# Layer-norm scaling of four sets on ScalarE, inside the recurrent stage of a four-layer graph network

## The chip, the cores and the metric

The kernel runs on 8 cores of one Trainium2 chip. Each core computes 16 of the 128 graphs and no data passes between cores. The time is that of the slowest core, in microseconds (us); the figure compared is the median over several runs.

## The reference

The input is x of 128 graphs x 128 nodes x 128 features, and an adjacency of 0 and 1 per graph. Four layers follow, each behind a layer norm without gain (mean 0, variance 1 over the 128 features) and a relu, each added back to x:

```
def _layernorm(x, axis=-1, eps=1e-05):
    m = jnp.mean(x, axis=axis, keepdims=True)
    v = jnp.var(x, axis=axis, keepdims=True)
    return (x - m) / jnp.sqrt(v + eps)
...
h = jnp.maximum(_layernorm(x, axis=-1), 0.0)
x = x + _L0_gnn_ref(h, adj, ...)   # 3 steps of aggregation and a GRU cell
h = jnp.maximum(_layernorm(x, axis=-1), 0.0)
x = x + _L1_gnn_ref(h, adj, ...)   # additive attention, softmax over rows
h = jnp.maximum(_layernorm(x, axis=-1), 0.0)
x = x + _L2_gnn_ref(h, adj, ...)   # additive attention, softmax over columns
h = jnp.maximum(_layernorm(x, axis=-1), 0.0)
x = x + _L3_gnn_ref(h, adj, ...)   # transformer layer, 8 heads, feed-forward
```

One step of the first layer, with A = (adj != 0):

```
m = jnp.einsum('bnd,de->bne', h, weight[i])
aggr = jnp.einsum('bst,bsd->btd', A, m)
h = _gru_cell(aggr, h, w_ih, w_hh, b_ih, b_hh)
# r = sigmoid(i_r + h_r), z = sigmoid(i_z + h_z), n = tanh(i_n + r * h_n), h = (1 - z) * n + z * h
```

## The kernel before

**Tiling.** A core's 16 graphs are 4 sets of 4 graphs (G = 4). A tile of one set is 128 x 512: 128 partitions and 4 x 128 columns. Two streams (s = 0, 1) hold one set each, so two turns (t = 0, 1) take the four sets through the recurrent layer.

**The layer norms.** They are numbered i: 0 to 3 (from GRU = 0) for the sets ahead of the recurrent layer, 4 to 7 (from ROWS = 4) ahead of the row attention, then the column attention and the projection. For each i VectorE computes statistics (`statistics`, `aggregate`: norm_stats, norm_mv, norm_vareps), GpSimd the power -0.5 of the variance (`inverse_root`, norm_rstd), and VectorE scales, in `normalise` (L153): per graph one instruction (x - mean) * rstd on 128 x 128. The buffers norm_mv, norm_rstd and norm_z are double, by i % 2. TensorE turns the scaled set in `turn_z` (L163) to features on partitions, called by `to_features`, into bank C or D. ScalarE takes it out of there with a relu, as gru_first (`take_first`) or, for the attention, as hT (`take_h`).

**The recurrent stage.** ORDER lists its 12 steps (t, k, s), numbered c = (t * 3 + k) * 2 + s. Each engine runs through them in program order and waits on semaphores that count steps:

- VectorE, for step c: gru_rn, gru_arg, then side work, gru_kept, the low half of the aggregate of step c + 1 (`agg_low`), gru_state, and the split into two halves (`halve`) of the same stream's next step c + 2.
- The side work: `statistics` in (t, 0, 1) and (t, 1, 1), `aggregate` in (t, 1, 0) and (t, 2, 0), `normalise` in (t, 1, 1) and (t, 2, 1), i.e. in steps c = 3, 5, 9, 11 for i = 2, 3, 4, 5. Further, adjacency masks (`adjacency`), some weights in the first steps, and `result`, which adds a finished set's state to x.
- TensorE, for step c: turns the split halves; the products of the hidden state; the aggregation over the neighbours (agg_b, bank A or B); and, behind its wait for the copied aggregate, the products with Wc. `to_features(i)` for i = 2 and 4 stands in (0, 2, 1) and (1, 2, 1) behind the split's turning. `to_features(1)` and `to_features(3)` stand in steps 0 and 6, ahead of the wait for the copied aggregate:

```
            if (k, s) == (0, 0):
                to_features(t * STREAMS + 1)
            pe.wait_ge(agg_hi_ready, c + 1)
            product(r_b[s], w["Wc"][:, k], 0, agg[s], ALL[:2])
```

- ScalarE, for step c: the copy of the aggregate (L426), gru_r and gru_z (Sigmoid), the two copies of the next step's nodes (L417), gru_n (Tanh). After gru_z of step 11 it calls `take_next`, which takes hT of the first attention set, and only then computes gru_n.
- GpSimd, for step c: gru_zh = z * h and gru_keep = 1 - z, both needed ahead of gru_state and gru_kept.

**The attention's beginning.** After step 11 TensorE computes the first scores and Wh from hT (`a.score(0)`, `a.make_wh(0)`), then turns the last state (`g.to_nodes(3)`, L339), which waits for gru_state of step 11, and then turns set i = 5 (`g.to_features(5)`).

Of the kernel before, what the change touches and what calls it, by code (L numbers as in the profile page):

```python
# [5 lines left out]
ALU, ACT, AX = mybir.AluOpType, mybir.ActivationFunctionType, mybir.AxisListType  # L6
# [3 lines left out]
P = 128  # L10
CORES = 8
GRAPHS = 128 // CORES
G = 4
SETS = GRAPHS // G
STREAMS = 2
# [15 lines left out]
GRU, ROWS, COLS, PROJ = (stage * SETS for stage in range(4))  # L31
# [7 lines left out]
def after(engine, semaphore, count):  # L39

    if count > 0:
        engine.wait_ge(semaphore, count)
# [15 lines left out]
def graphs_of(ap, m):  # L58

    return ap[:, m * G:(m + 1) * G]  # L60


def columns_of(ap, m):
    return graphs_of(ap, m).rearrange("p g c -> p (g c)")


def graph(g):
    return slice(g * P, (g + 1) * P)
# [6 lines left out]
class Maker:  # L75
# [8 lines left out]
    def sb2(self, what, shape, dt=F32):  # L84
        return [self.sb(f"{what}{s}", shape, dt) for s in range(STREAMS)]
# [11 lines left out]
def make_norm(mk, kept=None, kept_from=None):  # L97

    norm = Parts()
    norm.kept, norm.kept_from = kept, kept_from  # L100
    norm.stats, norm.mv = mk.sb2("stats", [P, G, 6]), mk.sb2("mv", [P, G, 2])
    norm.vareps, norm.rstd, norm.z = mk.sb2("vareps", [P, G]), mk.sb2("rstd", [P, G]), mk.sb2("z", [P, NB])
    norm.mv_done, norm.var_ready, norm.rstd_ready = mk.sem("mv_done"), mk.sem("var_ready"), mk.sem("rstd_ready")
    norm.z_ready, norm.z_turned = mk.sem("z_ready"), mk.sem("z_turned")
    return norm


def is_kept(norm, i):
    return norm.kept is not None and i >= norm.kept_from


def z_of(norm, i):
    return columns_of(norm.kept, i - norm.kept_from) if is_kept(norm, i) else norm.z[i % 2][:]


def statistics(nc, norm, i, x):
    for g in range(G):
        nc.vector.bn_stats(norm.stats[i % 2][:, g, :], x[:, graph(g)])  # L118
# [12 lines left out]
def moments(nc, dve, norm, i, x):  # L131
    statistics(nc, norm, i, x)
    dve.drain()
    aggregate(nc, dve, norm, i)
# [11 lines left out]
def normalise(nc, dve, norm, i, x):  # L146

    s, z = i % 2, z_of(norm, i)
    if not is_kept(norm, i):
        after(dve, norm.z_turned, i - 1)  # L150
    dve.wait_ge(norm.rstd_ready, i + 1)
    for g in range(G):
        inst = nc.vector.tensor_scalar(z[:, graph(g)], x[:, graph(g)], norm.mv[s][:, g, 0:1],  # L153
                                       norm.rstd[s][:, g:g + 1], ALU.subtract, ALU.mult)
    inst.then_inc(norm.z_ready, 1)


# [124 lines left out]
def gated_graph(nc, mk, io, w, x_sb, adj, norm, wt, banks):  # L282
# [8 lines left out]
    r, z, keep, n = (sb2(k, [P, NB]) for k in ("r", "z", "keep", "n"))  # L291
    rn, arg, kept, zh = (sb2(k, [P, NB]) for k in ("rn", "arg", "kept", "zh"))
# [12 lines left out]
    ORDER = [(t, k, s) for t in range(TURNS) for k in range(STEPS) for s in range(STREAMS)]  # L305

    def number(t, k, s):
        return (t * STEPS + k) * STREAMS + s

    def following(t, k, s):  # L310
        c = number(t, k, s) + 1
        return ORDER[c] if c < len(ORDER) else None
# [94 lines left out]
    def scalar(act):  # L407
        def take_first(m):
            act.wait_ge(norm.z_turned, GRU + m + 1)
            if m >= STREAMS:  # L410
                act.wait_ge(zh_ready, number(m // 2 - 1, 0, m % 2) + 1)
            nc.scalar.activation(first[m % 2][:], r_b[m % 2][:], ACT.Relu).then_inc(first_ready, 1)

        def take_nodes(t, k, s):
            for part in range(2):
                act.wait_ge(nodes_mm, number(t, k, s) * 2 + part + 1)
                inst = nc.scalar.activation(nodes[s][:, part, :], turn_b[s][part], ACT.Copy)  # L417
            inst.then_inc(nodes_ready, 1)

        def run(take_next):  # L420
            take_first(0)
            take_nodes(0, 0, 0)
            for t, k, s in ORDER:
                c, then = number(t, k, s), following(t, k, s)
                act.wait_ge(agg_mm, c + 1)
                nc.scalar.activation(agg[s][:, 0, :], agg_b[s][:], ACT.Copy).then_inc(agg_hi_ready, 1)  # L426
                if (k, s) == (0, 0):
                    take_first(t * STREAMS + 1)
                act.wait_ge(r_mm, c + 1)
                nc.scalar.activation(r[s][:], r_b[s][:], ACT.Sigmoid, bias=w["b_rz"][:, 0:1],  # L430
                                     scale=1 / GATE_SCALE).then_inc(r_ready, 1)
                act.wait_ge(z_mm, c + 1)
                nc.scalar.activation(z[s][:], z_b[s][:], ACT.Sigmoid, bias=w["b_rz"][:, 1:2],  # L433
                                     scale=1 / GATE_SCALE).then_inc(z_ready, 1)
                if then:
                    take_nodes(*then)
                else:
                    take_next()
                act.wait_ge(arg_ready, c + 1)
                nc.scalar.activation(n[s][:], arg[s][:], ACT.Tanh, bias=w["b_in"][:],  # L440
                                     scale=1 / GATE_SCALE).then_inc(n_ready, 1)
                if (k, s) == (STEPS - 1, 0) and t < TURNS - 1:
                    take_first((t + 1) * STREAMS)

        parts = Parts()
        parts.run = run
        return parts

    def vector(dve):
# [35 lines left out]
        def run():  # L485
            moments(nc, dve, norm, GRU, x_of(GRU))
            wt.gate_weights(dve)
            normalise(nc, dve, norm, GRU, columns_of(x_sb, 0))
            moments(nc, dve, norm, GRU + 1, x_of(GRU + 1))
            halve(0, 0, 0)  # L490
            wt.gate_biases(dve)
            adjacency(0)
            wt.folded_gates(dve, 0)
            normalise(nc, dve, norm, GRU + 1, columns_of(x_sb, 1))
            agg_low(0, 0, 0)
            for l in range(1, STEPS):
                wt.folded_gates(dve, l)
            adjacency(1)
            halve(0, 0, 1)
            for t, k, s in ORDER:  # L500
                c, then = number(t, k, s), following(t, k, s)
                ahead = GRU + (t + 1) * STREAMS
                dve.wait_ge(r_ready, c + 1)
                nc.vector.scalar_tensor_tensor(out=rn[s][:], in0=hn_b[s][:], scalar=w["b_hn"][:], in1=r[s][:],  # L504
                                               op0=ALU.add, op1=ALU.mult).then_inc(rn_done, 1)
                dve.wait_ge(in_mm, c + 1)
                dve.wait_ge(rn_done, c + 1)
                nc.vector.tensor_tensor(arg[s][:], agg_b[s][:], rn[s][:], ALU.add).then_inc(arg_ready, 1)  # L508
                if k == 0 and s == 0 and t > 0:
                    result(t * STREAMS - 1)  # L510
                if k == STEPS - 1 and s == 1 and t < TURNS - 1:
                    result(t * STREAMS)
                if (k, s) in ((0, 1), (1, 1)):
                    statistics(nc, norm, ahead + k, x_of(ahead + k))
                if (k, s) in ((1, 0), (2, 0)):
                    aggregate(nc, dve, norm, ahead + k - 1)
                if (k, s) in ((1, 1), (2, 1)):
                    normalise(nc, dve, norm, ahead + k - 1, columns_of(x_sb, (ahead + k - 1) % SETS))
                if (t, k, s) == (0, 0, 0):
                    wt.other_weights(dve)  # L520
                if (t, k, s) == (0, 0, 1):
                    wt.score_weights(dve, r_b[0])
                if (t, k, s) == (0, 1, 0):
                    wt.hidden_weights(dve)
                if k == STEPS - 1 and t < TURNS - 1:
                    adjacency((t + 1) * STREAMS + s)
                dve.wait_ge(n_ready, c + 1)
                dve.wait_ge(keep_ready, c + 1)
                nc.vector.tensor_tensor(kept[s][:], keep[s][:], n[s][:], ALU.mult).then_inc(kept_done, 1)  # L529
                if then:  # L530
                    agg_low(*then)
                dve.wait_ge(zh_ready, c + 1)
                dve.wait_ge(kept_done, c + 1)
                nc.vector.tensor_tensor(state[s][:], kept[s][:], zh[s][:], ALU.add).then_inc(state_ready, 1)  # L534
                if k < STEPS - 1:
                    halve(t, k + 1, s)
                elif t < TURNS - 1:
                    halve(t + 1, 0, s)
# [1296 lines left out]
```

## Time and profile before

| | |
|---|---|
| median of 3 runs | 264.76 us (264.59 to 267.27) |
| the profiled execution | 263.2 us |
| its span on the slowest core (5) | 261.4 us |
| spans of the eight cores | 255.6 to 261.4 us |
| busy, share of the span | TensorE 83%, VectorE 78%, ScalarE 52%, GpSimd 34% |

The profiled execution is one run; its span is the time from the first to the last instruction on a core, and what is between 261.4 and 263.2 us lies around it. In the rows, PE is a matmul on TensorE, PEld its weight load, DVE is VectorE, ACT is ScalarE, POOL is GpSimd. L153 is line 153 of the kernel before. "out<-in" gives the tiles that an instruction writes and reads. A time in brackets is how long the engine was idle before it and what released it. The recurrent stage lasts from about 18 to 95 us.

### The profile page before, as it was taken

The numbers are of one execution on the slowest core, as the hardware profiler recorded it, in microseconds if no ns is written. First come the engines' busy times: TensorE is split into PE (matmuls) and PEld (weight loads), VectorE is DVE, ScalarE is ACT, GpSimd is POOL, SyncE is SP. The second block draws the span as 40 slices with busy tenths as digits, with TensorE's granted clock in tenths as the row PEclk, the third lists the DMA queues.
The fourth block names the chain that finished last, engine by engine and source line by source line (L and its number), as shares of the span: only waits on it lengthen the run. The fifth ranks groups of instructions, "written<-read, shape, count | busy, mean of one in ns | idle before, by whom it ended". The sixth has DMA issues, their size and how long they took to land.

```text
span 261.4 us, 4690 instructions; the slowest of 8 cores (255.6 to 261.4 us)
## 1 busy us (share of the span) xinstructions
PE 216.5 (83%) x1652; PEld 135.9 (52%) x1652; DVE 204.2 (78%) x599; ACT 135.0 (52%) x292; POOL 87.8 (34%) x89
## 2 busy tenths in 40 slices
PE   5489898889998867778789966699999999977780
PEld 1144544445443555657676543366666666773670
DVE  0577999998989795687999956387776487999983
ACT  1026655566565673888879951253435555422230
POOL 8110434332275841113111397000000053472641
PEclk9658999999999998999999999799999999997996
DMA  5989910000000000000000498863000000000111
GB/s 124 281 175 418 393 48 0 3 0 1 3 1 0 0 3 0 0 3 3 1 0 3 142 240 208 139 186 60 3 3 3 4 3 3 0 3 38 43 41 41
DMA packets 8216, 17.09 MB, mean 65 GB/s; under 512 B 1280, under 2 KB 4608, under 8 KB 8064
## 3 DMA queue, kind: packets, MB, share of 16 engines
q1 hardware_dynamic: 7760, 14.75, 20.1%
q10 hardware_dynamic: 432, 2.04, 2.9%
q8 instruction: 13, 0.21, 0.4%
q14 instruction: 11, 0.09, 0.1%
HBM read 7.28 MB, written 4.19 MB: 44 GB/s over the span
## 4 chain that ended last, share of the span: by engine, by line
PE 31%; DVE 30%; DMA 12%; issue 11%; ACT 9%; SPq 2%; POOL 2%; DVEq 1%; POOLq 0%; ACTq 0%
DMA adj<-in_adj 6%; DMA k_scratch<-proj_k 4%; DVE ffn_xo L1542 4%; DVE norm_z L153 3%; ACT att_probs L733 3%; DVE gru_rn L504 3%; DVE gru_state L534 3%; DVE gru_split L462 2%; PE bankH L1192 2%; DVE gru_kept L529 2%; PE bankF L1182 2%; DMA k<-k_scratch 2%; PE bankG L1182 2%; SPq L964 2%; DVE gru_split L460 1%
## 5 line engine op out<-in xcount | busy, mean ns | idle before, releaser
L142 POOL TENSOR_TENSOR norm_rstd<-norm_vareps,minus_half 128x4 f32<-128x4 f32 x16 | 16.3, 1018 | 52.6 <-DVE norm_vareps L128 52.6
L142 POOL TENSOR_TENSOR ffn_norm_rstd<-ffn_norm_vareps,minus_half 128x4 f32<-128x4 f32 x4 | 4.1, 1032 | 53.5 <-DVE ffn_norm_vareps L128 53.5
L118 DVE BATCH_NORM_STATS2 norm_stats<-x_sb 128x6 f32<-128x128 f32 x64 | 13.9, 280 | 9.4 <-DMA x_sb<-in_x 9.1
L551 POOL TENSOR_TENSOR gru_zh<-gru_z,gru_state 128x512 f32<-128x512 f32 x8 | 10.2, 1270 | 21.3 <-ACT gru_z L433 21.3
L1234 DVE TENSOR_REDUCE attn_top<-bankA 128x4 f32<-128x512 f32 x16 | 11.0, 685 | 8.0 <-PE bankA L1132 7.6
L1234 DVE TENSOR_REDUCE attn_top<-bankB 128x4 f32<-128x512 f32 x16 | 11.0, 686 | 5.0 <-PE bankB L1132 4.9
L153 DVE TENSOR_SCALAR norm_z<-x_sb,norm_mv,norm_rstd 128x128 f32<-128x128 f32 x48 | 14.2, 359 | 0.8 <-POOL norm_rstd L142 0.7
L551 POOL TENSOR_TENSOR gru_zh<-gru_z,gru_first 128x512 f32<-128x512 f32 x4 | 5.1, 1268 | 22.9 <-ACT gru_z L433 22.9
L1542 DVE SCALAR_TENSOR_TENSOR ffn_xo<-ffn_centred,ffn_rstd,ffn_lifted 128x128 f32<-128x128 f32 x16 | 11.6, 776 | 1.2 <-DVE ffn_centred L1529 1.2
L1126 PE MATMUL bankA<-barred,minus_ident 128*128 128x512 bf16 x16 | 6.3, 396 | 5.9 <-DMA k<-k_scratch 5.1
L440 ACT ACTIVATE gru_n<-gru_arg,b_in 128x512 f32<-128x512 f32 x12 | 8.7, 722 | 3.1 <-DVE gru_arg L508 3.0
L1212 ACT ACTIVATE attn_probs<-bankE 128x512 f32<-128x512 f32 x10 | 6.0, 597 | 8.3 <-PE bankE L1132 8.3
L1459 ACT ACTIVATE ffn_hidden<-bankC,pack 128x512 f32<-128x512 f32 x4 | 2.7, 687 | 14.3 <-PE bankC L1410 14.3
L1212 ACT ACTIVATE attn_probs<-bankD 128x512 f32<-128x512 f32 x11 | 6.6, 597 | 6.9 <-PE bankD L1132 6.9
L1212 ACT ACTIVATE attn_probs<-bankC 128x512 f32<-128x512 f32 x11 | 6.6, 597 | 6.3 <-PE bankC L1132 6.3
L1435 PE MATMUL bankG<-pack,ffn_hidden 128*128 128x128 f32 x80 | 9.8, 275 | 0.0
L1435 PEld LDWEIGHTS bankG<-pack,ffn_hidden 128*128 128x128 f32 x80 | 9.6, 192 | 0.2
L430 ACT ACTIVATE gru_r<-bankD,b_rz 128x512 f32<-128x512 f32 x6 | 4.1, 688 | 10.6 <-PE bankD L344 10.6
L529 DVE TENSOR_TENSOR gru_kept<-gru_keep,gru_n 128x512 f32<-128x512 f32 x12 | 8.2, 687 | 1.5 <-ACT gru_n L440 1.2
L1353 POOL TENSOR_TENSOR ffn_rstd<-ffn_vareps,minus_half 128x4 f32<-128x4 f32 (+1 forms) x5 | 4.5, 907 | 14.1 <-DVE ffn_vareps L1523 14.1
L430 ACT ACTIVATE gru_r<-bankC,b_rz 128x512 f32<-128x512 f32 x6 | 4.1, 688 | 9.2 <-PE bankC L344 9.2
L534 DVE TENSOR_TENSOR gru_state<-gru_kept,gru_zh 128x512 f32<-128x512 f32 x12 | 8.3, 692 | 0.1
(336 smaller groups left out, 699.2 us busy)
## 6 DMA issues: line engine op xcount, KB each, us to landing
q<-q SPq DMA_DIRECT2D x7, 512.0 KB, 17.7
k<-k SPq DMA_DIRECT2D x3, 512.0 KB, 16.3
q_scratch<-proj_q SPq DMA_DIRECT2D x4, 384.0 KB, 4.0
k_scratch<-proj_k SPq DMA_DIRECT2D x4, 384.0 KB, 4.4
q<-q_scratch SPq DMA_DIRECT2D x8, 192.0 KB, 4.6
k<-k_scratch SPq DMA_DIRECT2D x8, 192.0 KB, 4.7
pack<-in_pack ACTq DMA_DIRECT2D x1, 1030.5 KB, 12.0
x_sb<-in_x SPq DMA_DIRECT2D x4, 256.0 KB, 14.1
```

The source lines that it names most:

```text
L118: nc.vector.bn_stats(norm.stats[i % 2][:, g, :], x[:, graph(g)])
L142: nc.gpsimd.tensor_tensor(norm.rstd[s][:], norm.vareps[s][:], w["minus_half"][:], ALU.pow).then_inc(norm.rstd_ready, 1)
L153: inst = nc.vector.tensor_scalar(z[:, graph(g)], x[:, graph(g)], norm.mv[s][:, g, 0:1], norm.rstd[s][:, g:g + 1], ALU.subtract, ALU.mult)
L440: nc.scalar.activation(n[s][:], arg[s][:], ACT.Tanh, bias=w["b_in"][:], scale=1 / GATE_SCALE).then_inc(n_ready, 1)
L529: nc.vector.tensor_tensor(kept[s][:], keep[s][:], n[s][:], ALU.mult).then_inc(kept_done, 1)
L534: nc.vector.tensor_tensor(state[s][:], kept[s][:], zh[s][:], ALU.add).then_inc(state_ready, 1)
L551: nc.gpsimd.tensor_tensor(zh[s][:], z[s][:], h_of(k, s)[:], ALU.mult).then_inc(zh_ready, 1)
L1182: inst = nc.tensor.matmul(o_b[go % 2][32 * j:32 * j + HD + 1, par * P:(par + 1) * P], v[:, go, 2 * j + par, :], probs[n % RING][:, graph(j ...
L1212: nc.scalar.activation(probs[n % RING][:], s2_b[n % RING][:], ACT.Exp).then_inc(probs_ready, 1)
L1234: nc.vector.reduce_max(out, s1_b[u % 2][:].rearrange("p (a n) -> p a n", a=PAIRS), AX.X).then_inc(top_ready, 1)
L1435: inst = nc.tensor.matmul(out_bank(f, g)[:, graph(g)], hidden[s][:, b, graph(g)], w["Wff2_T"][:, b, :], start=first and b == 0 and g == gr ...
L1542: inst = nc.vector.scalar_tensor_tensor(out=xo[s][:, graph(g)], in0=centred2[s][:, graph(g)], scalar=rstd2[s][:, g:g + 1], in1=lifted[s][: ...
```

## The change

In steps 3, 5, 9 and 11, `normalise` on VectorE is replaced by `shift`: one VectorE instruction that makes -mean * rstd for the four graphs of the set (tile norm_less, 128 x 4). The scaling itself becomes `scale` on ScalarE: four activations Identity(rstd * x + less), with scale and bias read per partition, each on 128 x 128. ScalarE runs it directly behind its copy of the aggregate of the next step: set i = 2 in step 4, i = 3 in step 6 and i = 4 in step 10. Set i = 5 has no following step; it is scaled behind gru_z of step 11, ahead of `take_next` and gru_n. `scale` waits for `shift`, for the buffer of norm_z and for the scaling of the set before. The next scaling on VectorE (i = 6) waits for that of i = 5, so that the counts of norm.z_ready stay in order. `by_scalar` is defined and not used.

```
+    if kept is not None:
+        norm.less, norm.less_ready = mk.sb2("less", [P, G]), mk.sem("less_ready")
...
     dve.wait_ge(norm.rstd_ready, i + 1)
+    if i == ROWS + STREAMS:
+        dve.wait_ge(norm.z_ready, i)
...
+def shift(nc, dve, norm, i):
+
+    s = i % 2
+    dve.wait_ge(norm.rstd_ready, i + 1)
+    nc.vector.scalar_tensor_tensor(out=norm.less[s][:], in0=norm.mv[s][:, :, 0], scalar=-1.0, in1=norm.rstd[s][:],
+                                   op0=ALU.mult, op1=ALU.mult).then_inc(norm.less_ready, 1)
+
+
+def scale(nc, act, norm, i, x):
+
+    s, z = i % 2, z_of(norm, i)
+    act.wait_ge(norm.z_turned, i - 1)
+    act.wait_ge(norm.z_ready, i)
+    act.wait_ge(norm.less_ready, i - GRU - STREAMS + 1)
+    for g in range(G):
+        inst = nc.scalar.activation(z[:, graph(g)], x[:, graph(g)], ACT.Identity, bias=norm.less[s][:, g:g + 1],
+                                    scale=norm.rstd[s][:, g:g + 1])
     inst.then_inc(norm.z_ready, 1)
...
+        def scale_after(c):
+            t, k, s = ORDER[c]
+            if c >= 0 and k > 0 and s == 1:
+                i = GRU + (t + 1) * STREAMS + k - 1
+                scale(nc, act, norm, i, columns_of(x_sb, i % SETS))
+
...
                 nc.scalar.activation(agg[s][:, 0, :], agg_b[s][:], ACT.Copy).then_inc(agg_hi_ready, 1)
+                scale_after(c - 1)
                 if (k, s) == (0, 0):
...
                 else:
+                    scale_after(c)
                     take_next()
...
                 if (k, s) in ((1, 1), (2, 1)):
-                    normalise(nc, dve, norm, ahead + k - 1, columns_of(x_sb, (ahead + k - 1) % SETS))
+                    shift(nc, dve, norm, ahead + k - 1)
```

## Rows read from the trace of the kernel before

**Rows 1.** The list of cores: span, mean granted TensorE clock.

```profile
core 0: 255.7 us, clock 0.980
...
core 5: 261.4 us, clock 0.947
```

**Rows 2.** Busy us (instructions) by stretch, core 5; then clock, DMA share, GB/s.

```profile
80.00:90.00 10.00, 9.04 (x61) 4.76 (x62) 8.85 (x24) 5.27 (x9) 7.24 (x7) 1.00 0.00 0
```

**Rows 3.** Chain that ended last, core 5: start us, us, what.

```profile
81.02 1.08 DVE norm_z L153 x4
```

**Rows 4.** Timeline of steps 7 and 9: start, us, [idle before, releaser].

```profile
67.43 0.75 DVE L504 SCALAR_TENSOR_TENSOR gru_rn<-bankH,b_hn,gru_r 128x512 f32<-128x512 f32 x1
...
70.01 0.69 DVE L529 TENSOR_TENSOR gru_kept<-gru_keep,gru_n 128x512 f32<-128x512 f32 x1 [0.25 <-POOL gru_keep L552]
...
73.01 0.75 DVE L504 SCALAR_TENSOR_TENSOR gru_rn<-bankG,b_hn,gru_r 128x512 f32<-128x512 f32 x1
...
78.70 0.74 DVE L504 SCALAR_TENSOR_TENSOR gru_rn<-bankH,b_hn,gru_r 128x512 f32<-128x512 f32 x1
...
80.94 1.17 DVE L153 TENSOR_SCALAR norm_z<-x_sb,norm_mv,norm_rstd 128x128 f32<-128x128 f32 x4
...
82.03 0.68 DVE L529 TENSOR_TENSOR gru_kept<-gru_keep,gru_n 128x512 f32<-128x512 f32 x1
...
85.01 0.74 DVE L504 SCALAR_TENSOR_TENSOR gru_rn<-bankG,b_hn,gru_r 128x512 f32<-128x512 f32 x1
```

**Rows 5.** Timeline of ScalarE, step 10.

```profile
80.91 0.58 ACT L426 ACTIVATE gru_agg<-bankA 128x512 f16<-128x512 f32 x1
...
83.79 0.69 ACT L430 ACTIVATE gru_r<-bankC,b_rz 128x512 f32<-128x512 f32 x1 [2.30 <-PE bankC L344]
```

**Rows 6.** Timeline of step 6, three engines.

```profile
57.91 0.60 ACT L426 ACTIVATE gru_agg<-bankA 128x512 f16<-128x512 f32 x1 [0.59 <-PE bankA L372]
...
58.79 0.57 PEld L163 LDWEIGHTS bankD<-ident,norm_z 128*128 128x128 f32 x4
...
61.45 0.75 DVE L504 SCALAR_TENSOR_TENSOR gru_rn<-bankG,b_hn,gru_r 128x512 f32<-128x512 f32 x1
```

**Rows 7.** Timeline of step 11 and the attention's first slot.

```profile
90.21 0.75 DVE L504 SCALAR_TENSOR_TENSOR gru_rn<-bankH,b_hn,gru_r 128x512 f32<-128x512 f32 x1 [0.86 <-ACT gru_r L430]
...
90.65 0.60 ACT L704 ACTIVATE hT<-bankC 128x512 f32<-128x512 f32 x1
...
91.39 1.10 PE L617 MATMUL bankC<-hT,W1a_all 128*128 128x512 f32 x2 [0.64 <-ACT hT L704]
...
91.67 1.93 DVE L153 TENSOR_SCALAR norm_z<-x_sb,norm_mv,norm_rstd 128x128 f32<-128x128 f32 x4
...
92.98 0.61 PE L645 MATMUL bankG<-pack,hT 128*128 128x130 f32 x4
...
93.53 0.68 DVE L529 TENSOR_TENSOR gru_kept<-gru_keep,gru_n 128x512 f32<-128x512 f32 x1
...
95.05 0.66 PE L339 MATMUL bankB<-ident,gru_state 128*128 128x128 f32 x4 [1.46 <-DVE gru_state L534]
```

**Rows 8.** Single lines' instructions, core 5: ns min/median/max, first and last start us.

```profile
L128 DVE TENSOR_SCALAR norm_vareps<-norm_mv x16: 170/171/457, 10.5 to 148.7; 128x4 f32<-128x4 f32 x16
...
L733 ACT ACTIVATE att_probs<-att_probsT,att_bias x16: 386/389/394, 121.3 to 138.8; 128x128 f32<-128x128 f32 x16
...
L1453 ACT ACTIVATE ffn_yT<-bankA,pack x2: 777/778/778, 213.2 to 231.9; 128x512 f32<-128x512 f32 x2
...
L700 ACT ACT_TABLE_LOAD  x1: 1283/1283/1283, 92.5 to 92.5; - x1
```

**Rows 9.** Timeline of ScalarE: four activations with one operand per partition.

```profile
107.47 1.14 ACT L748 ACTIVATE att_new<-bankA,att_inv 128x128 f32<-128x128 f32 x4
```

**Rows 10.** Busy us by stretch, core 5 and then core 0.

```profile
97.00:98.00 1.00, 1.00 (x5) 1.00 (x6) 0.97 (x5) 1.00 (x8) 0.00 (x0) 0.50 0.00 0
...
96.00:98.00 2.00, 1.31 (x11) 1.00 (x10) 1.62 (x5) 0.60 (x1) 0.96 (x1) 1.00 0.00 0
```

More of the change, by code:

```diff
@@ L154, in normalise, with by_scalar @@
                                        norm.rstd[s][:, g:g + 1], ALU.subtract, ALU.mult)
+    inst.then_inc(norm.z_ready, 1)
+def by_scalar(i):
+    return GRU + STREAMS <= i < ROWS + STREAMS
+def shift(nc, dve, norm, i):
[11 more added lines that the diff above has]
+                                    scale=norm.rstd[s][:, g:g + 1])
     inst.then_inc(norm.z_ready, 1)
```

## The prediction

> **What bounds the kernel now.** I read the list of cores first. The slowest core, 5, took 261.4 us at a granted clock of 0.947 and core 0 took 255.7 us at 0.980 [rows 1]. The profiled execution took 263.2 us, so 1.8 us lie around its span. The median of the three runs is 264.76 us, 1.56 us above that execution. I make the sum against 263.2 us and add 1.56 us at the end.
>
> Next is the table of busy times by stretch. In 80 to 90 us, inside the recurrent stage, VectorE is busy for 8.85 of 10 us, TensorE for 9.04 and ScalarE for 5.27 [rows 2]. Here one looks for an engine with room, and ScalarE has it. The chain of work that ended last shows that a scaling stands on it: the four norm_z instructions of step 9 hold 1.08 us of it [rows 3]. So work taken from VectorE in that place should be gained.
>
> The timeline prices it. The recurrent stage has 12 steps c = 0 to 11 in ORDER, two streams in turn. The step pitch is the distance between two gru_rn starts. Step 7 holds only statistics as side work and takes 73.01 - 67.43 = 5.58 us, of which VectorE waits 0.25 us for GpSimd's gru_keep. Step 9 holds statistics and a scaling and takes 85.01 - 78.70 = 6.31 us [rows 4]. The four scalings stand in steps 3, 5, 9 and 11 (sets i = 2, 3, 4, 5).
>
> **The change, part by part.**
>
> *Taken from VectorE:* four instructions per set, in step 9 a group of 1.17 us that moves what follows by 82.03 - 80.94 = 1.09 us [rows 4]. *Added to VectorE:* one `shift` of 128x4. The trace has no such instruction; the nearest is norm_vareps, also 128x4, at 0.17 us in the middle and 0.46 us at most [rows 8]. I take 0.2 us, since most are at the low end. Steps 3 and 9 then fall from 6.3 us towards the 5.58 us of step 7, whose 0.25 us wait the shift can fill: 0.73 to 0.92 us, taken as 0.8 us each. **Steps 3 and 9: -1.6 us** (-1.2 if a shift takes 0.46 us, -1.8 at best).
>
> *Added to ScalarE:* four ACTIVATE of 128x128 per set, with a bias and a scale read per partition. No row has this form. Its nearest rows: with one such operand from PSUM four take 1.14 us together [rows 9], and one from SBUF takes 0.39 us [rows 8]. What a second operand costs shows at 128x512: gru_agg without any takes 0.58 us, gru_r with one 0.69 us, ffn_yT with two 0.78 us [rows 5, 8]. So one of the new instructions takes about 0.39 + 0.09 = 0.48 us. Neighbours overlap by 0.1 us (four of some 0.38 us fill 1.14 us, not 1.5 us [rows 9]), so four take 3 x 0.38 + 0.48 = 1.6 us. The bounds are 1.1 us (the row of one operand) and 1.9 us (no overlap).
>
> *Where that lies free:* the scalings of sets 2 and 4 follow the aggregate's copy of steps 4 and 10. In step 10 this copy ends at 80.91 + 0.58 = 81.49 us and gru_r starts at 83.79 us after 2.30 us of idle time [rows 5]. With the 0.8 us gained, gru_r is due at 83.0 us, and the scaling ends at 83.1 us. What is next late is gru_rn at 85.01 us [rows 4], which has 0.5 us of slack behind gru_r's end at 84.48 us, so the 0.1 us costs nothing. At 1.9 us for a scaling the slack of 0.5 us would still about cover it. **Steps 4 and 10: 0.**
>
> *Where it isn't free, first place:* set 3 is scaled by VectorE in step 5, but by ScalarE only behind the copy of step 6. TensorE's queue in step 6 holds the turning of that set (bank D) ahead of its wait for the copy, and so ahead of the products with Wc. Before, it starts at 58.79 us, as soon as TensorE comes to it, while the copy runs from 57.91 to 58.51 us. The step's gru_rn starts at 61.45 us, 2.66 us after the turning [rows 6]. After, ScalarE starts the scaling about 58.4 us (neighbours overlap by 0.1 us) and ends at 60.0 us; the turning starts at 60.1 us. Queued behind it: the products with Wc, gru_r, gru_first and the split of step 7, which VectorE must have done before its gru_rn. All of them keep their distance to the turning, so gru_rn of step 6 comes 1.3 us later. That VectorE was rid of its scaling in step 5 gives nothing, as it waits. **Step 6: +1.3 us** (+0.8 to +1.6).
>
> *Second place:* in step 11 set 5 is scaled on ScalarE ahead of the attention's hT and of gru_n. The scaling needs the shift, which comes behind gru_arg. Before, hT starts at 90.65 us, VectorE's scaling at 91.67 us for 1.93 us, with gru_n beside it, and gru_kept at 93.53 us; TensorE turns the last state at 95.05 us [rows 7]. After: shift done at 91.9 us, scaling 91.95 to 93.5 us, hT to 94.1 us, gru_n from 94.0 to 94.7 us, gru_kept at 94.75 us, which is +1.2 us although VectorE lost 1.93 us of work. TensorE is later in the same way: score and Wh start 0.74 us behind hT's start and take 2.2 us (91.39 us to 92.98 + 0.61 us) [rows 7], so with hT at 93.5 us they end at about 96.3 us instead of 93.6 us, and the last state is turned at 96.3 us, +1.25 us. **Step 11: +1.25 us** (+0.8 to +1.6). The attention that follows starts from that transposed state and from hT of the next set, so I let it shift as a whole.
>
> **The sum:** -1.6 + 0 + 1.3 + 1.25 = +0.95 us, rounded to +0.9 us: 264.1 us for an execution like the profiled one, and 264.1 + 1.56 = 265.7 us for the median. With both ends of the costs: -1.8 + 0.8 + 0.8 = -0.2 us and -1.2 + 1.6 + 1.6 = +2.0 us, or 264.6 to 266.8 us.
>
> The Trainium skill, page "ScalarE: Activation LUTs", section "Rules for kernel authors", says that adds and multiplies belong on VectorE, not on ScalarE. By engine time alone that would price this change at 4 x (1.6 - 1.1) = +2 us, 266.8 us. This trace agrees on the order of the two prices but not that each set pays it: two of the four lie in idle time.
>
> **Rivals.**
>
> *The handover absorbs its delay.* The attention's head might have slack behind hT, so that step 11 costs nothing. For it: ScalarE and TensorE both have idle time around 94 us. Against: the last state is turned only when TensorE has finished score and Wh. It gives -1.6 + 1.3 = -0.3 us: 264.4 us. Chance 0.17.
>
> *Both delays vanish and all four places gain:* 4 x -0.8 = -3.2 us, 261.6 us, faster. It requires that TensorE isn't held by set 3's turning, against the order of its queue. Chance 0.04.
>
> *The clock, on the slower side.* On core 5 the granted clock was 0.50 (1.2 of 2.4 GHz) in 97 to 98 us, after TensorE had idled around 94 us; on core 0 it stayed at 1.00 there [rows 10]. After the change TensorE idles from the end of step 11's products until hT at 94.1 us, longer than now. If the clock then falls ahead of score and Wh, their 2.2 us become 4.4 us: 265.7 + 2.2 = 267.9 us. It decides once the slowest core is at 1.2 GHz before score(0), and the present fall a little later stays. Chance 0.15.
>
> *A table load.* If Identity needed another table than Sigmoid and Tanh, each scaling would add two loads of 1.28 us [rows 8], of which at least steps 6 and 11 would pay: 4 x 1.28 = 5.1 us, 270.8 us and more. Against it: the trace's three loads stand at the first Relu, the first Sigmoid and the first Exp, and the kernel's Identity later adds none. Chance 0.02. By the Trainium skill, page "ScalarE: Activation LUTs", section "Table sets: the hidden batching unit", identity is in every set, which would rule this out; no row shows it beside Sigmoid.
>
> **How the numbers follow.** The forecast has the remaining chance of 0.62. About 1% (2.6 us) is what a measurement of this kernel can tell from no change. The range takes the bounds of the costs, the absorbed handover and the clock's case: 263.9 to 267.9 us. Faster by over 1% (below 262.1 us) has 0.05: the fourfold gain and a little for chance. Slower by over 1% (above 267.4 us) has 0.15: most of the clock's case and the table load. Within 1% has 0.80.
>
> **What would show it.** In the changed profile, steps 3 and 9 should be 5.4 to 5.7 us long, with no norm_z on VectorE there. Each group of four Identity on ScalarE should take about 1.6 us, those of steps 4 and 10 with gru_r directly behind. In step 6 TensorE should idle 1 to 1.5 us until the scaling is done, with bank D's turning first, and VectorE should wait there for gru_first or gru_r. In step 11 gru_kept should start about 4.5 us after gru_rn instead of 93.53 - 90.21 = 3.3 us, with hT about 2.8 us later against gru_rn than before. The forecast is wrong if a scaling takes far from 1.6 us, if the products with Wc don't wait for it, if the attention's first slots swallow the delay, or if the clock falls elsewhere.

## The result and the profile after

| | before | after |
|---|---|---|
| median | 264.9 us (4 runs) | 269.05 us (4 runs, 267.77 to 270.04) |
| ratio to before | 1 | 1.0143, 95% interval 1.0101 to 1.0186 |
| profiled execution | 263.2 us | 268.64 us |
| its span on the slowest core | 261.4 us (core 5) | 266.8 us (core 4) |

The kernel became slower by 1.0 to 1.9%, 4.1 us between the medians, where 265.7 us in a range of 263.9 to 267.9 us was forecast. (The four runs before are the three named above and one more.) The same kernel was timed again beside the experiments: 267.07 us against 265.69 us, ratio 1.0086 (1.0047 to 1.0126). The ratios here and below leave out executions in which the cores of one die ran slower than the others; the medians hold them.

The list of cores after the change (span, mean granted clock), to be laid beside [rows 1]:

```profile
core 0: 265.2 us, clock 0.942
...
core 4: 266.8 us, clock 0.968
...
core 7: 257.3 us, clock 0.978
```

The spans of the eight cores lie 10 us apart, and the slowest core changes from run to run (4, 3, 1 and 7 in the four runs after), so two spans alone tell little. I cut each core's execution at marks that both kernels have, and compare the mean of the eight cores of one profiled execution of each:

| stretch | before | after | after, again |
|---|---|---|---|
| start, up to gru_rn of step 1 | 29.3 | 30.6 | 30.6 |
| recurrent stretch, gru_rn of step 1 to gru_rn of step 11 | 59.35 | 58.97 | 58.97 |
| handover, gru_rn of step 11 to the first att_x_pos | 17.4 | 20.0 | 20.1 |
| from there to the end | 152.3 | 153.2 | 152.9 |
| cores with a granted clock of 0.50 in the handover | 3 | 7 | 8 |

The recurrent stretch is the same within 0.1 us on all eight cores of one kernel. The handover takes few values: 16.76 us before on the five cores without a low clock, 18.35 to 18.43 us on the three with one. The start and the stretch to the end differ by several us between cores that run the same code. So the change shows in two lines: -0.4 us in the recurrent stretch and +2.6 us in the handover, together +2.2 us or a ratio of 1.0085. The rest of the first ratio, some 1.6 us, can only stand in the two lines in which the code wasn't changed. The ratio of the repetition, 1.0086, leaves nothing for it, although its one profiled execution again had a start of 30.6 us: in the profiled executions of the experiments, whose code is the same up to that mark, the start lies anywhere between 28.7 and 31.5 us.

**Where ScalarE's room went.** Busy times from 80 to 90 us on core 4 after, against [rows 2]:

```profile
80.00:90.00 10.00, 9.26 (x67) 4.71 (x66) 9.04 (x23) 8.50 (x16) 8.01 (x7) 1.00 0.00 1
```

ScalarE is busy for 8.50 of 10 us instead of 5.27 us. VectorE isn't less busy in this stretch (9.04 us): the steps have moved closer together.

**Steps 9 and 10**, where the plan works (timeline on core 4, to be laid beside [rows 4, 5]):

```profile
81.26 0.75 DVE L541 SCALAR_TENSOR_TENSOR gru_rn<-bankH,b_hn,gru_r 128x512 f32<-128x512 f32 x1
...
82.48 0.69 DVE L545 TENSOR_TENSOR gru_arg<-bankB,gru_rn 128x512 f32<-128x512 f32 x1 [0.47 <-DVE gru_rn L541]
...
83.84 0.57 ACT L461 ACTIVATE gru_agg<-bankA 128x512 f16<-128x512 f32 x1
...
83.87 0.21 DVE L171 SCALAR_TENSOR_TENSOR norm_less<-norm_mv,norm_rstd 128x4 f32<-128x4 f32 x1
...
84.00 0.68 DVE L566 TENSOR_TENSOR gru_kept<-gru_keep,gru_n 128x512 f32<-128x512 f32 x1
...
84.31 1.64 ACT L182 ACTIVATE norm_z<-x_sb,norm_less,norm_rstd 128x128 f32<-128x128 f32 x4
...
85.86 0.67 ACT L466 ACTIVATE gru_r<-bankC,b_rz 128x512 f32<-128x512 f32 x1
...
86.98 0.75 DVE L541 SCALAR_TENSOR_TENSOR gru_rn<-bankG,b_hn,gru_r 128x512 f32<-128x512 f32 x1
```

The shift (L171) takes 0.21 us, gru_kept follows at once, the copy of the aggregate and the scaling (L182, four in 1.64 us) run beside VectorE, and gru_r follows the scaling without a gap. Step 9 takes 86.98 - 81.26 = 5.72 us instead of 6.31 us.

**Step 6**, where TensorE's queue holds the turning of set 3 ahead of the products with Wc (timeline on core 4, beside [rows 6]):

```profile
59.34 0.60 ACT L461 ACTIVATE gru_agg<-bankA 128x512 f16<-128x512 f32 x1 [0.58 <-PE bankA L401]
...
59.84 1.64 ACT L182 ACTIVATE norm_z<-x_sb,norm_less,norm_rstd 128x128 f32<-128x128 f32 x4
...
61.58 0.42 PEld L192 LDWEIGHTS bankD<-ident,norm_z 128*128 128x128 f32 x4 [1.48 <-issue]
...
61.62 0.63 PE L192 MATMUL bankD<-ident,norm_z 128*128 128x128 f32 x4 [1.01 <-ACT norm_z L182]
...
62.28 0.60 ACT L441 ACTIVATE gru_first<-bankD 128x512 f32<-128x512 f32 x1 [0.81 <-PE bankD L192]
...
62.91 0.43 DVE L497 CAST gru_split<-gru_first 128x512 f16<-128x512 f32 x1 [1.65 <-ACT gru_first L441]
```

The scaling starts 0.50 us behind the copy's start, and bank D's weight load waits for its end. It starts 2.24 us behind the copy's start instead of 0.88 us (58.79 - 57.91). VectorE's split, at 62.91 us, waits for gru_first.

**Step 11 and the handover** (timeline on core 4, beside [rows 7]; L741 is hT, L477 gru_n, L566 gru_kept, L654 the first score, L682 Wh, L368 the turning of the last state):

```profile
92.19 0.75 DVE L541 SCALAR_TENSOR_TENSOR gru_rn<-bankH,b_hn,gru_r 128x512 f32<-128x512 f32 x1 [0.81 <-ACT gru_r L466]
...
93.65 0.45 DVE L171 SCALAR_TENSOR_TENSOR norm_less<-norm_mv,norm_rstd 128x4 f32<-128x4 f32 x1
...
94.22 1.65 ACT L182 ACTIVATE norm_z<-x_sb,norm_less,norm_rstd 128x128 f32<-128x128 f32 x4 [1.48 <-DVE norm_less L171]
...
95.77 0.57 ACT L741 ACTIVATE hT<-bankC 128x512 f32<-128x512 f32 x1
...
96.25 0.71 ACT L477 ACTIVATE gru_n<-gru_arg,b_in 128x512 f32<-128x512 f32 x1
...
96.49 2.04 PE L654 MATMUL bankC<-hT,W1a_all 128*128 128x512 f32 x2 [3.76 <-ACT hT L741]
...
96.99 0.69 DVE L566 TENSOR_TENSOR gru_kept<-gru_keep,gru_n 128x512 f32<-128x512 f32 x1 [2.89 <-ACT gru_n L477]
...
99.62 0.68 PE L682 MATMUL bankG<-pack,hT 128*128 128x130 f32 x4
...
100.13 0.60 PE L368 MATMUL bankB<-ident,gru_state 128*128 128x128 f32 x4
```

From gru_rn on: the shift ends at +1.91 us, hT starts at +3.58 us (before +0.44 us), gru_kept at +4.80 us (before +3.32 us), the last state is turned at +7.94 us (before +4.84 us). The first score's two matmuls take 2.04 us, where before they took 1.10 us [rows 7]. The chain that ended last runs through this place on ScalarE and TensorE (start us, us, what), where before it held norm_z and gru_kept of VectorE:

```profile
93.74 0.38 DVE norm_less L171
...
94.22 1.65 ACT norm_z L182 x4
...
95.86 0.49 ACT hT L741
...
96.49 2.04 PE bankC L654 x2
```

The granted clock says why the matmuls take twice as long. Two stretches of core 4, and then the same stretch on core 0, the one core of that execution whose clock stayed up (the column before the last two is the clock; its level 0.50 is 1.2 GHz, 1.00 is 2.4 GHz):

```profile
97.00:98.00 1.00, 1.00 (x2) 0.15 (x1) 0.90 (x2) 1.00 (x1) 0.00 (x0) 0.50 0.00 0
...
98.00:99.00 1.00, 1.00 (x4) 0.58 (x3) 0.48 (x2) 0.46 (x2) 0.00 (x0) 0.50 0.00 0
...
97.00:98.00 1.00, 0.95 (x7) 0.64 (x6) 0.90 (x2) 1.00 (x1) 0.00 (x0) 1.00 0.00 0
```

On core 0 the last state is turned at +6.34 us, on core 4 at +7.94 us. The fall doesn't come at the same place on all cores: on five of the eight the first score's two matmuls took 2.0 us, on cores 0, 6 and 7 they took 1.10 us, and on 6 and 7 the clock fell only as they ended, for Wh. Before, the clock stayed at 1.00 until the last state was turned on every core, and on three cores (1, 3 and 5) it fell behind that, about where Wh of the second set starts; [rows 10] shows core 5.

Last, the durations of the two new lines (ns min/median/max, first and last start):

```profile
L171 DVE SCALAR_TENSOR_TENSOR norm_less<-norm_mv,norm_rstd x4: 146/204/449, 47.8 to 93.7; 128x4 f32<-128x4 f32 x4
...
L182 ACT ACTIVATE norm_z<-x_sb,norm_less,norm_rstd x16: 477/480/492, 48.2 to 95.4; 128x128 f32<-128x128 f32 x16
```

### The profile page after: what moved, and what is told of

It reads as the page before. It is cut to its first block, busy times and chain, and to the rows that moved or that the text cites. A ratio compares the mean times of both kernels' runs of the same rounds, so it can differ in the third digit from the quotient of the medians.

```text
span 266.8 us, 4694 instructions; the slowest of 8 cores (257.3 to 266.8 us)
## 1 busy us (share of the span) xinstructions
PE 218.0 (82%) x1652; PEld 137.6 (52%) x1652; DVE 201.2 (75%) x587; ACT 141.1 (53%) x308; POOL 88.6 (33%) x89
## 3 DMA queue, kind: packets, MB, share of 16 engines
q10 hardware_dynamic: 432, 2.04, 2.9%
## 4 chain that ended last, share of the span: by engine, by line
PE 30%; DVE 30%; DMA 12%; issue 11%; ACT 10%; POOL 3%; SPq 2%; DVEq 1%; POOLq 0%; ACTq 0%
DMA adj<-in_adj 7%; DVE ffn_xo L1579 4%; DMA k_scratch<-proj_k 3%; ACT att_probs L770 3%; DVE gru_rn L541 3%; DVE gru_split L499 2%; DMA k<-k_scratch 2%; DVE gru_arg L545 2%; PE bankF L1219 2%; DVE gru_state L571 2%; PE bankH L1229 2%; PE bankG L1219 2%; DVE gru_kept L566 2%; DVE norm_z L157 2%; DVE gru_split L497 2%
## 5 line engine op out<-in xcount | busy, mean ns | idle before, releaser
L566 DVE TENSOR_TENSOR gru_kept<-gru_keep,gru_n 128x512 f32<-128x512 f32 x12 | 8.2, 687 | 4.0 <-ACT gru_n L477 3.6
L477 ACT ACTIVATE gru_n<-gru_arg,b_in 128x512 f32<-128x512 f32 x12 | 8.7, 721 | 2.9 <-DVE gru_arg L545 2.8
L1496 ACT ACTIVATE ffn_hidden<-bankC,pack 128x512 f32<-128x512 f32 x4 | 2.8, 688 | 13.7 <-PE bankC L1447 13.7
L157 DVE TENSOR_SCALAR norm_z<-x_sb,norm_mv,norm_rstd 128x128 f32<-128x128 f32 x32 | 8.9, 341 | 1.2 <-POOL norm_rstd L144 1.2
L401 PE MATMUL bankA<-gru_A,gru_nodes 128*128 128x128 f16 x48 | 4.1, 235 | 4.8 <-DVE Wc L265 3.4
```

## The experiments

All are compared by the marks above, as means of eight cores, and by time. Each ratio is to the kernel before, on the same chip.

**The changed kernel again, and its gap filled.** The first run repeats the changed kernel:

> The changed kernel, unaltered, beside the next three. Marks used below: the recurrent stretch is from gru_rn of step 1 to gru_rn of step 11 (59.35 us before, 59.05 us after), the handover is from gru_rn of step 11 to the first att_x_pos (mean of the eight cores 17.4 us before, 20.0 us after). Clock theory (set 5's scaling holds hT, TensorE idles 3.8 us, and the granted clock falls to 0.50 in the score and Wh products on nearly every core): handover about 20 us again, six to eight cores with a stretch at 0.50 near 90 to 100 us, time near 269 us. Rival theory (the loss came from the start or from the later stages by chance): the handover comes out anywhere between 17.4 and 20 us, and the median returns towards 266 us.

The second gives TensorE work in the gap and changes nothing else:

```
+        def fill():
+            pe.wait_ge(gru.z_ready, gru.last_step(SETS - STREAMS))
+            pe.wait_ge(barred_ready, 1)
+            for _ in range(16):
+                nc.tensor.matmul(wh_b[0][0][:], w["identb"][:], columns_of(barred, 0), start=True, stop=True)
...
+            a.fill()
             a.score(0)
```

> The changed kernel with 16 matmuls of 128x512 in bf16 on TensorE, about 3.5 us, in its idle gap ahead of score(0); their result is overwritten. ScalarE and VectorE do exactly what they do in the changed kernel. Clock theory: no stretch at 0.50 in the handover on most cores, the handover falls by 1.4 to 2 us to about 18.3 us, and the time by about 1.5 to 2 us against the changed kernel, to 267 us. Rival theory (the delay is only that of gru_n and hT behind the scaling, the clock has nothing to do with it): handover stays 20 us, time 269 us.

| | recurrent stretch | last state turned | handover | cores at 0.50 | ratio (95% interval) |
|---|---|---|---|---|---|
| changed_again | 58.97 | +7.61 | 20.07 | 8 | 1.0086 (1.0047 to 1.0126) |
| filled_gap | 58.98 | +6.35 | 18.53 | 0 | 1.0022 (0.9985 to 1.0059) |

In the repetition the handover and the clock came as expected, the time did not: 267.07 us and not near 269 us. With the gap filled the ratio is 0.6% lower, about 1.7 us; the two intervals overlap a little. The timeline on core 3 with the gap filled, TensorE and one row of VectorE:

```profile
90.14 3.62 PE L678 MATMUL bankE<-links,identb 128*128 128x512 bf16 x16
...
93.98 1.13 PE L654 MATMUL bankC<-hT,W1a_all 128*128 128x512 f32 x2 [0.22 <-ACT hT L748]
...
95.60 0.61 PE L689 MATMUL bankG<-pack,hT 128*128 128x130 f32 x4
...
96.11 0.66 PE L368 MATMUL bankB<-ident,gru_state 128*128 128x128 f32 x4
...
97.02 0.16 DVE L871 TENSOR_TENSOR att_low<-att_Wh,att_top 128x4 f32<-128x4 f32 x1 [0.36 <-ACT att_Wh L755]
```

The added matmuls end 0.22 us ahead of the score, and the score's two matmuls take 1.13 us instead of 2.04 us. hT starts at +3.59 us and gru_n is as late as in the changed kernel, but no core's clock falls. So a low clock accounts for 20.07 - 18.53 = 1.54 us of the handover in the repeated run. The kernel before isn't free of this cost: its mean of 17.38 us holds 0.62 us over the 16.76 us of its cores at full clock. Of the 2.7 us that the handover became longer, the late hT and gru_n by themselves are therefore 18.53 - 16.76 = 1.77 us, and what the clock costs more than before is 1.54 - 0.62 = 0.92 us.

Of the 1.77 us, 1.50 us stand already in the turning of the last state (+6.35 us against +4.84 us). The further 0.27 us come by way of VectorE. The copy of Wh is late on ScalarE, behind gru_n and the table load, and VectorE waits 0.36 us for it ahead of att_low (the last row above). From there VectorE's queue lies 1.82 us later than before, and with it the scaling of set 6, for which TensorE waits with the turning of that set. All that follows on TensorE and ScalarE is 1.77 us later than before.

**Undoing one place at a time.** The sets that ScalarE scales become a list; for a set outside it, VectorE's `normalise` stands in its old place:

```
+BY_SCALAR = (2, 3, 4)      # or (2, 4), or (5,)
...
-    if i == ROWS + STREAMS:
+    if by_scalar(i - 1):
         dve.wait_ge(norm.z_ready, i)
...
-                scale(nc, act, norm, i, columns_of(x_sb, i % SETS))
+                if by_scalar(i):
+                    scale(nc, act, norm, i, columns_of(x_sb, i % SETS))
...
-                    shift(nc, dve, norm, ahead + k - 1)
+                    if by_scalar(ahead + k - 1):
+                        shift(nc, dve, norm, ahead + k - 1)
+                    else:
+                        normalise(nc, dve, norm, ahead + k - 1, columns_of(x_sb, (ahead + k - 1) % SETS))
```

> Only sets 2, 3 and 4 are scaled by ScalarE; set 5 goes back to VectorE in step 11. Clock theory with my sum for the rest: recurrent stretch 59.05 us as in the changed kernel, handover 17.4 us as before (three or so of eight cores at 0.50), time 264.5 us, ratio to the kernel before 0.998. Rival theory (the hold of set 3 in step 6 or the later stages cost the time): the time stays at 267 us or more, ratio 1.01.

> Only sets 2 and 4 are scaled by ScalarE, in the idle time behind the copies of steps 4 and 10; sets 3 and 5 go back to VectorE. By my sum (steps 3 and 9 give 0.8 us each, the holds of steps 6 and 11 are gone): recurrent stretch 57.8 us (1.6 us under before), handover 17.4 us, time 263.2 us, ratio 0.994. Rival theory (scalings on ScalarE cost something even in idle time): recurrent stretch 59 us or more, ratio 1.00.

> Only set 5 is scaled by ScalarE, ahead of hT and gru_n in step 11 as in the changed kernel; sets 2, 3 and 4 stay on VectorE. Clock theory: recurrent stretch 59.35 us as before, handover 20 us as in the changed kernel with six to eight cores at 0.50, time 2.6 us over the kernel before, ratio 1.010, so this part alone costs more than the whole change. Rival theory (the loss needs the other parts too): handover near 17.4 us, ratio 1.00.

| | recurrent stretch | handover | cores at 0.50 | ratio (95% interval) |
|---|---|---|---|---|
| sets_2_3_4 | 58.98 | 17.35 | 3 | 0.9976 (0.9938 to 1.0015) |
| sets_2_4 | 57.77 | 17.16 | 2 | 0.9903 (0.9862 to 0.9944) |
| set_5_alone | 59.34 | 20.44 | 8 | 1.0117 (1.0068 to 1.0165) |

The parts add. Without set 5 the handover is the old one. Without set 3 as well, step 5 takes 6.42 us instead of 7.62 us, which is the hold of step 6. Set 5 alone brings the whole loss, and on three of its eight cores the clock stayed at 0.50 twice as long as on the others (handover 21.0 us each). The stages would give sets 2 and 4 a ratio of 0.993; the measured interval holds it, with its middle lower.

**Set 5 on ScalarE, elsewhere in step 11.** First behind hT, but still ahead of gru_n; then behind gru_n:

```
                 else:
-                    scale_after(c)
                     take_next()
+                    scale_after(c)          # hT_first
...
                                      scale=1 / GATE_SCALE).then_inc(n_ready, 1)
+                if not then:
+                    scale_after(c)          # set_5_last, in place of the line above
```

> The changed kernel with set 5's scaling moved behind hT but still ahead of gru_n. hT starts 0.44 us behind the last gru_rn, as before, so TensorE has its score and Wh early, but gru_n and the last state are still late. If holding hT (TensorE idle, then a low clock in score and Wh) is what costs: the last state is turned at 5.9 us instead of 7.6 us, handover about 18.3 us with three to five cores at 0.50, ratio to the kernel before about 1.002. If holding gru_n is what costs: handover 19.5 us or more, ratio 1.007.

> The changed kernel with set 5's scaling behind both hT and gru_n of step 11, so neither waits for it; the table load for Exp and the copy of Wh now wait for it. Recurrent stretch 59.0 us. The last state comes 0.8 us earlier than before, but the next hT waits for Wh's copy at about 6.2 us instead of 6.0 us: handover 17.4 to 17.7 us, time 264.7 us, ratio 0.999. Rival theory (any scaling of set 5 on ScalarE costs): handover 19 us, ratio 1.005.

> Sets 2 and 4 on ScalarE behind the copies of steps 4 and 10, set 5 behind gru_n of step 11, set 3 on VectorE. The parts should add: recurrent stretch 57.8 us, handover 17.4 to 17.7 us, ratio about 0.994, so no better than sets 2 and 4 alone. If the handover is shorter than 17.2 us, this is the best version.

| | recurrent stretch | hT | last state turned | handover | cores at 0.50 | ratio (95% interval) |
|---|---|---|---|---|---|---|
| hT_first | 58.98 | +0.43 | +5.87 | 19.56 | 6 | 1.0108 (1.0065 to 1.0151) |
| set_5_last | 58.97 | +0.43 | +4.45 | 17.76 | 4 | 0.9972 (0.9935 to 1.0010) |
| sets_2_4_and_5_last | 57.76 | +0.43 | +4.45 | 17.42 | 1 | 0.9960 (0.9919 to 1.0001) |

hT_first met neither case whole. The last state came at the +5.9 us of the first, but the handover of 19.6 us and the ratio are those of the second, in which holding gru_n costs. Two things add up. On the two cores at full clock the handover is 17.78 us, 1.0 us more than before: that is the hold of gru_n, without the clock. And the clock fell on six cores and not on three to five; on core 3 it stayed low for 13.7 us, for a handover of 23.3 us (the mean of the other seven is 19.0 us). Its timeline on this core, ScalarE and TensorE:

```profile
89.32 0.60 ACT L741 ACTIVATE hT<-bankC 128x512 f32<-128x512 f32 x1
...
90.06 1.10 PE L654 MATMUL bankC<-hT,W1a_all 128*128 128x512 f32 x2 [0.64 <-ACT hT L741]
...
90.92 1.66 ACT L182 ACTIVATE norm_z<-x_sb,norm_less,norm_rstd 128x128 f32<-128x128 f32 x4 [0.99 <-DVE norm_less L171]
...
92.48 0.71 ACT L477 ACTIVATE gru_n<-gru_arg,b_in 128x512 f32<-128x512 f32 x1
...
94.76 0.66 PE L368 MATMUL bankB<-ident,gru_state 128*128 128x128 f32 x4 [2.49 <-DVE gru_state L571]
...
96.63 1.21 PE L682 MATMUL bankF<-pack,hT 128*128 128x130 f32 x4 [0.78 <-ACT hT L741]
```

The gap has only moved: TensorE has hT early and its scores by 92.3 us, and then waits 2.5 us for the last state, whose gru_n stands behind the scaling. The clock falls afterwards on five of the six cores, here ahead of Wh of the second set (1.21 us for four matmuls that take 0.68 us at full clock in filled_gap).

set_5_last holds neither. On its core 3, gru_n starts 0.41 us behind the score's first matmul, the scaling comes next, then the table load (L738), the copy of Wh, and the next hT last:

```profile
87.45 1.10 PE L655 MATMUL bankC<-hT,W1a_all 128*128 128x512 f32 x2 [0.64 <-ACT hT L742]
...
87.86 0.72 ACT L476 ACTIVATE gru_n<-gru_arg,b_in 128x512 f32<-128x512 f32 x1 [0.55 <-DVE gru_arg L546]
...
88.48 1.64 ACT L182 ACTIVATE norm_z<-x_sb,norm_less,norm_rstd 128x128 f32<-128x128 f32 x4
...
90.14 1.28 ACT L738 ACT_TABLE_LOAD   x1
...
90.73 0.66 PE L368 MATMUL bankB<-ident,gru_state 128*128 128x128 f32 x4 [1.07 <-DVE gru_state L572]
...
92.08 0.60 ACT L742 ACTIVATE hT<-bankD 128x512 f32<-128x512 f32 x1
...
92.29 0.16 DVE L865 TENSOR_TENSOR att_low<-att_Wh,att_top 128x4 f32<-128x4 f32 x1 [1.02 <-ACT att_Wh L749]
```

The last state is turned 0.4 us earlier than before, and ScalarE takes hT of the next set a little earlier too, at +5.80 us instead of +5.97 us. The handover is longer all the same (17.29 us on cores at full clock, against 16.76 us before). What scaling and table load hold back is the copy of Wh. VectorE waits 1.02 us for it ahead of att_low (last row), and its queue, with the statistics and the scaling of set 6, lies 0.58 us later than before. TensorE then waits 0.51 us for that scaling, here on core 0, at full clock:

```profile
103.06 0.63 PE L192 MATMUL bankC<-ident,norm_z 128*128 128x128 f32 x4 [0.51 <-DVE norm_z L157]
```

This turning starts at +11.54 us instead of +11.04 us, and what follows, up to att_x_pos, keeps the delay of 0.5 us. It is the path that gave filled_gap its further 0.27 us. With set 3 on VectorE (sets_2_4_and_5_last) the handover is the same, and the result no better than that of sets 2 and 4 alone, as expected.

**The best version.** Sets 2 and 4 in more rounds, and the same with the gap that the kernel before already has filled as well:

```
             a.make_wh(0)
+            a.fill()        # 6 matmuls as above, on bank F, behind gru_z of step 11
             g.to_nodes(SETS - 1)
```

> Sets 2 and 4 alone on ScalarE, unaltered, in more rounds. Its stages say -1.6 us (recurrent stretch 57.8 us against 59.35 us), ratio 0.994; the first ratio of 0.990 held a further 1 us by chance if this is so. If the stages miss something, the ratio stays at 0.990.

> The same with 6 matmuls of 128x512 in bf16, about 1.3 us, in TensorE's idle gap behind the first Wh and ahead of turning the last state (1.4 us); their result is overwritten. Clock theory: no core at 0.50 in the handover, handover 16.8 us on all cores (against 18.4 us on the two or three cores of eight that fall), time 0 to 1 us below sets 2 and 4 alone, ratio about 0.992. Rival theory (the fall near 97 us has nothing to do with that gap): two to four cores at 0.50 as before and no gain.

| | recurrent stretch | handover | cores at 0.50 | median | ratio (95% interval) |
|---|---|---|---|---|---|
| sets_2_4_again | 57.78 | 17.18 | 2 | 263.31 us | 0.9914 (0.9882 to 0.9946) |
| sets_2_4_filled | 57.78 | 16.76 | 0 | 262.14 us | 0.9863 (0.9810 to 0.9916) |

Busy time and clock from 95 to 96 us on core 6, first without and then with the added matmuls:

```profile
95.00:96.00 1.00, 1.00 (x6) 1.00 (x6) 0.66 (x6) 0.32 (x2) 0.08 (x1) 0.50 0.00 0
```

```profile
95.00:96.00 1.00, 0.58 (x5) 0.61 (x6) 1.00 (x5) 1.00 (x6) 0.00 (x0) 1.00 0.00 0
```

Without them this core's clock fell to 0.50 behind the gap; with them all eight cores took 16.76 to 16.77 us for the handover. This is one execution: without the filling the clock fell on 10 of 32 cores (before, sets_2_3_4, sets_2_4 and its repetition), and if cores fell independently, none of eight would come by chance in about one of twenty executions (an estimate). The filling of the long gap, 0 of 8 against 23 of 24, is the stronger case.

For sets 2 and 4 in more rounds the stages say 0.993 again, and so do the medians (263.31 against 265.17 us); the ratio of 0.9914 has 0.993 in its interval. The stages say 0.4 us between the two versions; the two ratios lie 0.5% apart, and their intervals overlap. By these ratios both versions are faster than the kernel before, by about 1%; the changed kernel, at 1.0086 and 1.0143, was slower than it.

## Why the prediction was wrong

- **Price of one scaling on ScalarE** (1.6 us for four): right. It took 1.64 us, 0.48 us for each instruction. The Trainium skill, page "ScalarE: Activation LUTs", section "What ACT_TABLE_LOAD costs", gives a duration that grows with the columns and with each operand read per partition; an estimate from its figures is about 0.48 us for this form, and this trace agrees.
- **Steps 3 and 9** (-1.6 us): right in sum. Step 3 went from 6.24 to 5.33 us, step 9 from 6.31 to 5.72 us, and step 8 was 0.1 us shorter. Step 9 gave less than my 0.8 us, as its shift ends 2.81 us behind gru_rn, in step 3 2.38 us. In the row above VectorE is idle for 0.47 us ahead of gru_arg; but that is not the reason, for in sets_2_4 gru_arg starts 0.85 us behind gru_rn, as before, the shift itself takes 0.58 us and ends at 2.81 us all the same, and the step takes 5.72 us. What holds VectorE until then isn't shown; GpSimd's `links` runs beside it, from 2.19 us on, and nothing of GpSimd beside the shift of step 3.
- **Steps 4 and 10** (0): right; both scalings fill the idle time ahead of gru_r exactly.
- **Step 6** (+1.3 us): right. sets_2_3_4 against sets_2_4 gives +1.21 us.
- **Step 11** (+1.25 us; measured +2.6 and +2.7 us in the handover): the step that failed, twice. First in size: at full clock the last state came at +6.35 us, 1.50 us later and not 1.25 us, as the shift took 0.45 us there and not 0.2 us; and the attention did not just shift as a whole, for its first att_x_pos came 1.77 us later (18.53 against 16.76 us). The further 0.27 us are the wait for Wh's copy on VectorE, which the sum had left out. Second, and larger, in the clock: the sum put it at nothing, as if the clock stayed as it was, and gave its fall a chance of 0.15. It fell on 7 of 8 cores after, and on all 8 in two further runs. A low clock then holds 1.54 us of the handover, as filled_gap shows by giving it back, where it had held 0.62 us before: 0.92 us more.
- **The rival of the clock** had the mechanism and the place right: TensorE idle until hT, then score and Wh at 1.2 GHz. Its price of +2.2 us was more than twice the 0.9 us measured: the fall often came only behind the score, and the fall of before, in Wh of the second set, didn't stay beside it: on seven of eight cores, in both executions, the clock was back at 1.00 when that began. I weighed it too low, though [rows 10] showed core 5 falling after an idle time of 1.5 us (cores 1 and 3 of that execution did too), and I was lengthening such a time to 3.8 us. I read the clock of two cores only where eight were to be had.
- **The absorbed handover** (0.17) is refuted by sets_2_3_4, and with it the fourfold gain. **The table load** is refuted: no load stands beside the scalings.
- **The range** ended at 267.9 us, just where the clock's case was priced, and left no room for the start and the last stretch, in which the first measurement fell out 1 to 2 us longer; why it did is open. The stages alone give 264.76 + 2.2 = 267.0 us, inside the range and 1.3 us above the forecast: that much is the failed step, the rest isn't.

## What to carry to other kernels

Work may go to an idle engine only where its result isn't awaited by a queue that holds other things behind it: the same four instructions were free behind two copies, cost 1.2 us in front of a queued transpose, and 3 us in front of the next stage's input. Behind that input, but ahead of a copy that VectorE waited for, they still cost 0.5 us. Where a move makes TensorE wait for some us, price the products that follow at half the clock, less what the kernel loses to it already, and look at that place on all eight cores; filling the gap with matmuls whose result isn't used tells this cost apart from the delay. Where spans of cores vary by more than the effect, compare stretches between marks: here they repeat within 0.1 us.

## What the runs showed of the hardware

- The fall of the clock differs between cores that run the same program. With 1.5 us of idle time ahead of the last state's turning, 3, 3, 2 and 2 of 8 cores fell (before, sets_2_3_4, sets_2_4 and its repetition); with 3.8 us ahead of the score, 7, 8 and 8 (after, its repetition, set_5_alone). With 2.5 us ahead of that turning 6 fell (hT_first), with 1.07 us 4 and 1 (set_5_last, sets_2_4_and_5_last). With the gap filled none fell.
- The shift of 128 x 4 took 0.15 us in step 3, where no instruction of GpSimd ran beside it, and 0.20 to 0.58 us where one did: 0.20 us in step 5, 0.45 us in step 11, where it ended at 94.10 us, as GpSimd's gru_zh did (92.82 + 1.26 = 94.08 us), and in step 9 0.21 us in the changed kernel but 0.58 us in sets_2_4. VectorE's scaling of set 5 before, 1.93 us instead of 1.1 us, overlapped a gru_zh in the same way. Whether GpSimd holds VectorE there wasn't tried.
